# The last two states of a state-space scan in token halves, and the output in four tiles

## The chip, the cores and the metric

The kernel runs on the eight cores of one Trainium2 chip, the same program on each, with no traffic between the cores. The time is the device time of the slowest core in microseconds (us). Two executions of one kernel are compared by the median of several runs.

## The reference

Two layers with residuals over x of shape 2 x 2048 x 256; each core takes 512 tokens of one sequence.

```python
x = x + ssm(layernorm(x), ...)     # 16 states per channel
x = x + moe(layernorm(x), ...)     # 8 experts, top 2, and a shared expert

# ssm: xc = silu(causal_conv(x)); delta = softplus(xc Wd + bd); B, C = xc Wb, xc Wc
h = exp(A * dt) * h + dt * xt * bt          # scan over tokens, for each of 16 states
y = sum over n of h[n] * c[n]
out = (y * sigmoid(x Wg + bg)) Wo + bo

# moe: share = squared sigmoid score of the two chosen experts, 0 for the others
out = sum over e of share[e] * square(relu(x Wup[e])) Wdown[e]
out = out + square(relu(x Wsup)) Wsdown     # the shared expert, in float32
```

## The kernel before

Channels lie on the partitions (two blocks of 128, `DH` = 2), tokens on the free axis. A core first folds the 1536 tokens ahead of its own into a start state, then scans its own 512 tokens for each of `N` = 16 states in turn (units "own"). For one state n: ScalarE makes the decays (`decay`), GpSimd or TensorE the inputs, VectorE scans (`scan`, line 1145, one instruction per channel block), then h is multiplied by a broadcast row of C (`weigh`, VectorE line 1160 or GpSimd line 682; states 0, 2, 4, 7, 10 and 13 belong to GpSimd), and TensorE adds the product onto `yacc` in two PSUM banks by an identity matmul (`sum_state`, line 1467). The weighed product lies in a ring of two buffers (`P_RING` = 2), so state n may be weighed only after the sum of state n - 2; a scanned state lies in a ring of three.

State 15 alone is cut into two halves of 256 tokens (`token_parts`): VectorE scans half 0, weighs it, scans half 1, weighs it. Then for the halves j = 0, 1 of the tokens: gate (`yg`, line 1201), output projection on TensorE (line 1512 bias, 1519 products), residual (1206), LayerNorm statistics (1211, 1214; ScalarE's logarithm and exponential at 905, 907; shift 1219), normalising (ScalarE 911 for half 0, VectorE 1230 for half 1), transposes on TensorE (1310, 1528), copies to `xn2T` (float32) and `xb` (bfloat16) (913, 914, 1232, 916). Between these TensorE runs a few "fills", matmuls of zeros that keep it active (`fill`, line 1474; `LAST_FILL`, `CHAIN_FILL`).

The feed-forward part on TensorE, in program order: scores of half 0, transposes of half 1, first expert's up-projection of half 0, scores of half 1, the same of half 1, the shared expert's up-projection over all 512 tokens (`shared_up`, 1547), then for seven steps `expert_up(e + 1)` (1564) and `expert_down(e)` (1576). The shared expert's down-projection (`shared_down`, 1554) of token tiles 0 and 1 stands behind step e = 2, that of tiles 2 and 3 ahead of the last `expert_down`. ScalarE does the relu (925, 930) and the shared square (932), VectorE routes (1245 to 1266), squares (`square`, 1273) and adds each expert's tile, times its share, to `fin` (1280; shared tiles 1286). Every engine works its queue in program order; each wait is on a counted semaphore. The output `fin` is stored by SyncE in two pieces of 256 KB (line 606), each after its second tile is complete.

Of the kernel before, what the change touches and what calls it, by code (L numbers as in the profile page):

```python
# [26 lines left out]
P = 128  # L27
# [112 lines left out]
def build(nc, x, small, rows, w_front, w_gate, w_tail, w_up, w_down, out, sizes):  # L140
# [24 lines left out]
    with ExitStack() as ctx:  # L165
# [120 lines left out]
        turned = wk[:, 2:4].rearrange("p j (h t) -> p j h t", h=DH)  # L286

        attn = slot[0].rearrange("p i (k d) -> p (i k) d", d=D)

        up_banks = wk[:, 0:HM]  # L290
# [4 lines left out]
        def down_tile(e, k):  # L295

            return tile_of((6, 7, 1, 2)[k] if e == E - 1 else (4 if e % 2 == 0 else 6) + k // 2, k)

        def shared_tile(k):
            return tile_of((3, 3, 3, 0)[k], k)  # L300
# [5 lines left out]
        SHARED_AT = 2  # L306
        sums = [(0, k) for k in range(KT)]
        for i in range(1, E - 1):
            sums += [(i, k) for k in range(KT)]
            if i == SHARED_AT:  # L310
                sums += [("shared", 0), ("shared", 1)]
# [64 lines left out]
        down_mm, sh_down_mm, summed, half_stored = (sem(s) for s in ("down_mm", "sh_down_mm", "summed", "half_stored"))  # L376
# [161 lines left out]
        assert N - 1 not in POOL_C  # L538
# [9 lines left out]
        def _(sp):  # L548
# [55 lines left out]
            for j in range(2):  # L604
                sp.wait_ge(summed, sums_after(E - 1, 2 * j + 1))
                sp.dma_start(out.rearrange("(k p) d -> p k d", p=P)[:, 2 * j:2 * j + 2, :], fin[:, 2 * j:2 * j + 2, :]).then_inc(half_stored, 16)
            for c in range(NCH):
                sp.wait_ge(bc_stored[c], 16)
            sp.wait_ge(half_stored, 2 * 16)
# [98 lines left out]
        def _(act):  # L708
# [193 lines left out]
            for j in range(2):  # L902
# [5 lines left out]
                if j == 0:  # L908
                    act.wait_ge(shift2_made, 1)
                    for k in range(2):  # L910
                        s.activation(xn2[:, k, :], x1[:, k, :], ACT.Identity, bias=shift2[:, k:k + 1], scale=rstd2[:, k:k + 1]).then_inc(normed2, 1)
            act.wait_ge(xn2_turned, 1)
            s.copy(xn2T[:, :, 0:2 * P], turned[:, 0]).then_inc(xn2_copied, 1)
            s.copy(xb[:, :, 0:2 * P], turned[:, 0]).then_inc(xb_made, 1)
            act.wait_ge(xn2_copied_v, 1)
            s.copy(xb[:, :, 2 * P:], xn2T[:, :, 2 * P:]).then_inc(xb_made, 1)
# [3 lines left out]
            def relu_of(e):  # L920
                if e >= 2:
                    act.wait_ge(squared, e - 1)
                for i, part in enumerate((slice(0, HM - 1), slice(HM - 1, HM))):
                    act.wait_ge(up_mm, 2 * e + i + 1)
                    s.activation(hr[:, e % 2, part], wk[:, part, :], ACT.Relu).then_inc(relu_h, 1)  # L925

            relu_of(0)
            for j in range(HM):
                act.wait_ge(sh_up_mm, j + 1)
                s.activation(shr[:, j, :], shared_banks[j], ACT.Relu).then_inc(sh_relu, 1)  # L930
                act.wait_ge(sh_relu, j + 1)
                s.activation(shr[:, j, :], shr[:, j, :], ACT.Square).then_inc(sh_squared, 1)
            for e in range(1, E):
                relu_of(e)


        @block.vector
        def _(dve):
# [195 lines left out]
            def scan(n, part=slice(0, CH)):  # L1134
                q = FIRST_OWN + n
                dec, inp = operands(q)
                if part.start == 0:
                    wait_operands(q)
                    if n >= H_RING:
                        dve.wait_ge(*weighted(n - H_RING))  # L1140
                else:
                    dve.wait_ge(half_scanned, 1)
                for h in range(DH):
                    first = h_first[:, h, n:n + 1] if part.start == 0 else hb[:, n % H_RING, h, part.start - 1:part.start]
                    last = v.tensor_tensor_scan(hb[:, n % H_RING, h, part], both(dec)[:, h, part], both(inp)[:, h, part],  # L1145
                                                first, ALU.mult, ALU.add)
                last.then_inc(used if part.stop == CH else half_scanned, 1)

            def weigh(n, part=slice(0, CH)):
# [5 lines left out]
                if part.stop == CH:  # L1155
                    dve.wait_ge(used, FIRST_OWN + n + 1)
                else:
                    dve.wait_ge(half_scanned, 1)
# [24 lines left out]
            for n in range(N):  # L1183
                if n + 1 < N and maker[FIRST_OWN + n + 1] == "dve":
                    make_input(FIRST_OWN + n + 1)
                if n < N - 1:
                    scan(n)
                    if n >= WEIGH_LAG:
                        weigh(n - WEIGH_LAG)
            for n in range(N - 1 - WEIGH_LAG, N - 1):  # L1190
                weigh(n)
            for part in token_parts(N - 1):
                scan(N - 1, part)
                weigh(N - 1, part)


            dve.wait_ge(gate_made, 1)
            for j in range(2):
                two = slice(2 * j * P, 2 * (j + 1) * P)
                dve.wait_ge(y_summed, N + j)  # L1200
# [20 lines left out]

            residual(0)
            statistics2(0)
            residual(1)
            make_shift2(0)
# [7 lines left out]

            step = [0]
# [40 lines left out]
            def add_expert(e, k, told):  # L1275

                dve.wait_ge(down_mm, told)
                if e > 0:
                    dve.wait_ge(summed, last_sum(e, k))
                v.scalar_tensor_tensor(out=fin[:, k, :], in0=down_tile(e, k), scalar=share[:, k, e:e + 1],  # L1280
                                       in1=fin[:, k, :] if e > 0 else x1[:, k, :], op0=ALU.mult, op1=ALU.add).then_inc(summed, 1)

            def add_shared(k):
                dve.wait_ge(sh_down_mm, max(k, 1))
                dve.wait_ge(summed, last_sum("shared", k))
                v.tensor_tensor(fin[:, k, :], shared_tile(k), fin[:, k, :], ALU.add).then_inc(summed, 1)
# [3 lines left out]
            for e in range(E - 1):  # L1290
# [5 lines left out]
                if e == SHARED_AT:  # L1296
                    for k in (0, 1):
                        add_shared(k)
# [7 lines left out]
        def _(pe):  # L1306
# [153 lines left out]
            def sum_state(n):  # L1460

                made, count = weighted(n)
                for j, part in enumerate(token_parts(n)):
                    pe.wait_ge(made, count + j)
# [38 lines left out]
            for n in range(N - SUM_LAG, N):  # L1503
# [6 lines left out]
            for k in range(KT):  # L1510
                for h in range(DH):
                    t.matmul(attn[:, k, h * P:(h + 1) * P], half_b[:, h:h + 1].broadcast_to([DH * 2 * N, P]), boT,
                             start=(k % 2 == 0 and h == 0), stop=False, skip_group_check=True)
            fill(spare, CHAIN_FILL["gated"])
            pe.wait_ge(tail_loaded, 2 * 16)
            for k in range(KT):
                pe.wait_ge(gated, k // 2 + 1)
                for h in range(DH):
                    last = t.matmul(attn[:, k, :], yg[:, h, k * P:(k + 1) * P], WoT[:, h, :], start=False, stop=(h == DH - 1),
                                    skip_group_check=True)  # L1520
                if k % 2:
                    last.then_inc(attn_mm, 1)
# [8 lines left out]
            def score(j):  # L1531

                pe.wait_ge(xn2_copied_v if j else xn2_copied, 1)
                pe.wait_ge(x1_made, 2)
# [6 lines left out]

            fill(spare, CHAIN_FILL["xn2"])
            turn_xn2(0)
            fill(spare, CHAIN_FILL["second"])
            def shared_up(j):
                for h in range(DH):
                    last = t.matmul(shared_banks[j], suT[:, h, j * P:(j + 1) * P], xn2T[:, h, :], start=(h == 0), stop=(h == DH - 1))  # L1547
# [11 lines left out]
            def expert_up(e, part=slice(0, CH)):  # L1559
                for j in range(HM):  # L1560
                    if e > 0 and j != 1:
                        pe.wait_ge(relu_h, 2 * e - 1 + (j == HM - 1))
                    for h in range(DH):
                        last = t.matmul(up_banks[:, j, part], wuT[:, e, h, j * P:(j + 1) * P], xb[:, h, part], start=(h == 0),  # L1564
# [15 lines left out]
            score(0)  # L1580
            turn_xn2(1)
            pe.wait_ge(expert_loaded, E * 16)
            pe.wait_ge(xb_made, 1)
            expert_up(0, slice(0, CH // 2))
            score(1)
            pe.wait_ge(xb_made, 2)
            expert_up(0, slice(CH // 2, CH))
            shared_up(0)
            pe.wait_ge(score_exp, 1)
            shared_up(1)  # L1590
            shared_up(2)
            for e in range(E - 1):
                expert_up(e + 1)
                if e < 2:
                    pe.wait_ge(sh_relu, e + 1 if e == 0 else HM)
                expert_down(e)
                if e == SHARED_AT:
                    pe.wait_ge(sh_squared, HM)
                    shared_down((0, 1))
            pe.wait_ge(summed, sums_after("shared", 1))  # L1600
            pe.wait_ge(relu_h, 2 * E - 1)
# [69 lines left out]
```

## Time and profile before

| | us |
|---|---|
| median of 3 runs | 240.55 (238.61 to 245.15) |
| the profiled execution | 240.17 |
| its span, slowest core (6) | 238.4 |
| spans of the eight cores | 231.5 to 238.4 |
| TensorE, VectorE, ScalarE, GpSimd busy | 203.0, 188.4, 151.4, 109.6 |

The span runs from the first to the last instruction of a core; the run's time is 1.77 us longer. Busy times are sums over the whole span, over stages with different limits.

### The profile page before, as it was taken

The numbers are of one execution on the slowest core, as the hardware profiler recorded it, in microseconds if no ns is written. First come the engines' busy times: TensorE is split into PE (matmuls) and PEld (weight loads), VectorE is DVE, ScalarE is ACT, GpSimd is POOL, SyncE is SP. The second block draws the span as 40 slices with busy tenths as digits, with TensorE's granted clock in tenths as the row PEclk, the third lists the DMA queues.
The fourth block names the chain that finished last, engine by engine and source line by source line (L and its number), as shares of the span: only waits on it lengthen the run. The fifth ranks groups of instructions, "written<-read, shape, count | busy, mean of one in ns | idle before, by whom it ended". The sixth has DMA issues, their size and how long they took to land.

```text
span 238.4 us, 3376 instructions; the slowest of 8 cores (231.5 to 238.4 us)
## 1 busy us (share of the span) xinstructions
PE 203.0 (85%) x1096; PEld 140.2 (59%) x1096; DVE 188.4 (79%) x360; ACT 151.4 (63%) x232; POOL 109.6 (46%) x75
## 2 busy tenths in 40 slices
PE   8689274899899799949998898899768989999993
PEld 3242132367566583337797887698547865557672
DVE  3885669548987995898959889999999956648794
ACT  2486558596997699884999996842453005773550
POOL 1103200849922157709989937997993200000000
PEclk9999859599999999997999999999999999999999
DMA  4900243059899179453346450232040000000002
GB/s 140 299 12 0 73 70 88 14 81 143 120 125 150 21 137 291 88 98 88 92 99 125 186 129 8 80 96 37 7 44 3 0 0 0 0 4 1 0 3 88
DMA packets 8545, 18.11 MB, mean 76 GB/s; under 512 B 1104, under 2 KB 3664, under 8 KB 8400
## 3 DMA queue, kind: packets, MB, share of 16 engines
q1 hardware_dynamic: 6944, 14.47, 25.1%
q0 software_dynamic: 1152, 3.15, 9.4%
q10 hardware_dynamic: 432, 0.29, 0.4%
q8 instruction: 9, 0.15, 0.2%
q14 instruction: 8, 0.07, 0.1%
HBM read 20.26 MB, written 0.79 MB: 88 GB/s over the span
## 4 chain that ended last, share of the span: by engine, by line
PE 50%; DVE 15%; issue 11%; ACT 10%; DMA 6%; POOL 6%; ACTq 0%; DVEq 0%; POOLq 0%; SPq 0%
PE banks L1432 15%; DVE xin L1145 6%; PE banks L1352 5%; PE banks L1362 5%; PE banks L1467 4%; PE banks L1564 4%; PE banks L1576 4%; POOL ring L670 2%; PE banks L1310 2%; DMA Bb<-bc_far 2%; DMA small_s<-small 2%; PE banks L1554 2%; PE banks L1547 2%; DMA Bb<-bc_own 2%; ACT banks L887 2%
## 5 line engine op out<-in xcount | busy, mean ns | idle before, releaser
L1432 PEld LDWEIGHTS banks<-diag,uT 128*128 128x128 f32 x496 | 59.1, 196 | 11.9 <-issue 10.5
L1432 PE MATMUL banks<-diag,uT 128*128 128x128 f32 x496 | 60.8, 281 | 6.2 <-DVE ring L1130 5.5
L1130 DVE SCALAR_TENSOR_TENSOR ring<-banks,ring 128x1024 f32<-128x1024 f32 x32 | 38.0, 1221 | 9.0 <-ACT ring L883 3.6
L670 POOL TENSOR_TENSOR ring<-u,Bb 128x1024 f32<-128x1024 f32 x12 | 28.2, 2372 | 15.8 <-DMA Bb<-bc_far 14.4
L1467 PE MATMUL banks<-xn,ident 128*128 128x256 f32 x128 | 30.3, 383 | 2.8 <-POOL xn L682 1.7
L1467 PEld LDWEIGHTS banks<-xn,ident 128*128 128x128 f32 x128 | 23.9, 190 | 7.8 <-POOL xn L682 3.1
L887 ACT ACTIVATE banks<-delta_own,negA 128x512 f32<-128x512 f32 x20 | 13.0, 682 | 20.7 <-DVE xin L1145 20.7
L1127 DVE SCALAR_TENSOR_TENSOR ring<-banks,ring 128x512 f32<-128x512 f32 x32 | 20.5, 685 | 6.2 <-PE banks L1432 3.7
L623 POOL TENSOR_SCALAR_AFFINE_SELECT diag<-BT 128x512 f32<-128x512 f32 (+1 forms) x17 | 14.9, 881 | 20.4 <-ACT BT L797 15.6
L673 POOL TENSOR_TENSOR ring<-u_own,Bb 128x1024 f32<-128x1024 f32 x10 | 23.5, 2368 | 0.3 <-issue 0.3
L1145 DVE TENSOR_TENSOR_SCAN xin<-banks,h_first,ring 128x512 f32<-128x512 f32 (+1 forms) x20 | 23.3, 1210 | 0.0
L637 POOL TENSOR_TENSOR u<-delta,xc 128x512 f32<-128x512 f32 x6 | 9.6, 1600 | 22.5 <-DVE delta L1003 22.5
L682 POOL TENSOR_TENSOR xn<-xin,xc 128x1024 f32<-128x1024 f32 x6 | 14.1, 2355 | 10.2 <-PE banks L1467 5.1
L883 ACT ACTIVATE banks<-R,negA 128x1024 f32<-128x1024 f32 x16 | 17.3, 1107 | 2.2 <-DVE ring L1130 2.2
L925 ACT ACTIVATE xc<-banks 128x1024 bf16<-128x1024 f32 (+1 forms) x16 | 12.1, 806 | 9.6 <-PE banks L1564 8.4
L1362 PE MATMUL banks<-xc,wf 128*128 128x512 f32 x32 | 17.7, 679 | 0.0
L883 ACT ACTIVATE ring<-R,negA 128x1024 f32<-128x1024 f32 x16 | 17.5, 1138 | 0.0
L1352 PE MATMUL banks<-xpT,gate 128*128 128x512 f32 x24 | 13.2, 701 | 2.4 <-ACT xpT L748 2.4
L1145 DVE TENSOR_TENSOR_SCAN xin<-ring,h_first,banks 128x512 f32<-128x512 f32 x12 | 14.6, 1261 | 0.0
L1280 DVE SCALAR_TENSOR_TENSOR u<-banks,share,u 128x256 f32<-128x256 f32 x28 | 12.1, 477 | 2.0 <-PE banks L1576 1.4
L1160 DVE TENSOR_TENSOR xn<-xin,banks 128x1024 f32<-128x1024 f32 (+1 forms) x11 | 12.1, 1104 | 0.4
L1474 PE MATMUL banks<-still 128*128 128x512 bf16 x40 | 11.1, 422 | 1.1 <-DVE still L940 1.1
(153 smaller groups left out, 337.4 us busy)
## 6 DMA issues: line engine op xcount, KB each, us to landing
Bb<-bc_far SPq DMA_DIRECT2D x8, 512.0 KB, 5.2
wuT<-w_up POOLq DMA_DIRECT2D x4, 384.0 KB, 8.8
wdT<-w_down POOLq DMA_DIRECT2D x4, 384.0 KB, 10.3
xc<-bc_own SPq DMA_DIRECT2D x6, 256.0 KB, 7.1
Bb<-bc_own SPq DMA_DIRECT2D x3, 512.0 KB, 4.0
xpT<-w_tail SPq DMA_DIRECT2D x1, 1032.0 KB, 9.5
xin<-x SPq DMA_DIRECT2D x2, 512.0 KB, 8.3
Bb<-bc_near SPq DMA_DIRECT2D x2, 512.0 KB, 4.8
```

The source lines that it names most:

```text
L623: g.affine_select(out=dst, in_=values, compare_op=ALU.is_equal, fill=0.0, base=0, pattern=[[0, count], [-1, P]], channel_multiplier=1).the ...
L670: g.tensor_tensor(sum_in_sbuf(q), u[:, h, a:b], row, ALU.mult).then_inc(input_pool, 1)
L673: g.tensor_tensor(both(sum_in_sbuf(q)), src, row.unsqueeze(1).broadcast_to([P, DH, CH]), ALU.mult).then_inc(input_pool, 1)
L883: last = s.activation(dst, R[:, h, a:b], ACT.Exp, scale=negA[:, h, n:n + 1])
L887: last = s.activation(both(dst)[:, i], src, ACT.Exp, scale=negA[:, i, n:n + 1])
L1127: last = v.scalar_tensor_tensor(out=both(drop)[:, i], in0=both(keep)[:, i], scalar=1.0, in1=both(drop)[:, i], op0=ALU.mult, op1=ALU.mult, ...
L1130: last = v.scalar_tensor_tensor(out=drop, in0=keep, scalar=1.0, in1=drop, op0=ALU.mult, op1=ALU.mult, accum_out=acc[:, 1, h, n:n + 1])
L1145: last = v.tensor_tensor_scan(hb[:, n % H_RING, h, part], both(dec)[:, h, part], both(inp)[:, h, part], first, ALU.mult, ALU.add)
L1352: last = t.matmul(result("conv", c, h), conv_diag[:, h * TAPS + k, :], src, start=(k == 0), stop=(k == TAPS - 1))
L1362: last = t.matmul(result("z", c, o), WdT[:, h, o * P:(o + 1) * P], xc[:, c, h], start=False, stop=(h == DH - 1))
L1432: last = t.matmul(sum_in_psum(q)[:, col:col + P], uT[:, a // P + k, i * P:(i + 1) * P], diag[:, d % DIAGS, k * P:(k + 1) * P], start=True, ...
L1467: last = t.matmul(yacc[:, i, h], ident[:], weighed(n)[:, h, i * CH // 2:(i + 1) * CH // 2], start=(n == 0 and h == 0), stop=False, skip_gr ...
```

## The change

- `HALVED` = 2: states 14 and 15 are both cut into token halves. VectorE's new order: scan 14 and 15 half 0; weigh 14 and 15 half 0; scan 14 half 1; gate half 0; scan 15 half 1; weigh 14 half 1; residual and statistics of half 0; weigh 15 half 1; shift of half 0; gate half 1; residual and statistics of half 1; then as before.
- TensorE: both states' sums of half 0, projection of half 0, both sums of half 1, transposes of half 0, projection of half 1, first expert and shared up-projection of half 0, transposes of half 1, scores of half 0, shared down-projection of tiles 0 and 1, scores of half 1, first expert and shared up-projection of half 1, then the seven steps without the shared part.
- ScalarE: relu and square of the shared expert by halves, those of half 0 ahead of the scores.
- The shared tiles 0 and 1 are added first on VectorE, ahead of the routing. PSUM banks are reassigned for this: the projection and the transposes take the banks of `yacc`.
- All fills behind the states are set to 0.
- The output goes in four tiles of 128 KB, tiles 0 and 2 from SyncE, tiles 1 and 3 from ScalarE's queue.

```diff
-LAST_FILL = (2, 0, 0)
-CHAIN_FILL = {"gated": 0, "xn2": 6, "second": 2}
+LAST_FILL = (0, 0, 0)
+CHAIN_FILL = {"gated": 0, "xn2": 0}
+HALVED = 2
...
-            return (slice(0, CH),) if n < N - 1 else (slice(0, CH // 2), slice(CH // 2, CH))
+            return (slice(0, CH),) if n < N - HALVED else (slice(0, CH // 2), slice(CH // 2, CH))
...
+            for k in (0, 2):
+                sp.wait_ge(summed, sums_after(E - 1, k))
+                sp.dma_start(out[k * P:(k + 1) * P, :], fin[:, k, :]).then_inc(tile_stored, 16)
...
+            inverse_std2(1)
+            for j in range(HM):
+                shared_square(j, 0, first)
             act.wait_ge(xn2_copied_v, 1)
-            s.copy(xb[:, :, 2 * P:], xn2T[:, :, 2 * P:]).then_inc(xb_made, 1)
+            s.copy(xb[:, :, second], xn2T[:, :, second]).then_inc(xb_made, 1)
...
+            for k in (1, 3):
+                act.wait_ge(summed, sums_after(E - 1, k))
+                act.dma_start(out[k * P:(k + 1) * P, :], fin[:, k, :]).then_inc(tile_stored, 16)
...
+            first, second = token_parts(N - 1)
+            for n in range(N - HALVED, N):
+                scan(n, first)
+            for n in range(N - HALVED - WEIGH_LAG, N - HALVED):
+                weigh(n)
+            for n in range(N - HALVED, N):
+                weigh(n, first)
+            scan(N - 2, second)
+            gate_states(0)
+            scan(N - 1, second)
+            weigh(N - 2, second)
             residual(0)
             statistics2(0)
+            weigh(N - 1, second)
+            make_shift2(0)
+            gate_states(1)
             residual(1)
-            make_shift2(0)
             statistics2(1)
             make_shift2(1)
...
+            for n in range(N - HALVED, N):
+                sum_state(n, (0,))
+            fill(banks[:, 1], CHAIN_FILL["gated"], start=False)
+            project_out(0)
+            for n in range(N - HALVED, N):
+                sum_state(n, (1,))
...
+            fill(spare, CHAIN_FILL["xn2"])
+            turn_xn2(0)
+            project_out(1)
             pe.wait_ge(expert_loaded, E * 16)
             pe.wait_ge(xb_made, 1)
-            expert_up(0, slice(0, CH // 2))
+            pe.wait_ge(xn2_copied, 1)
+            expert_up(0, first)
+            for j in range(HM):
+                shared_up(j, 0, first)
+            turn_xn2(1)
+            score(0)
+            pe.wait_ge(sh_squared, HM)
+            pe.wait_ge(xn2_copied_v, 1)
+            shared_down((0, 1))
             score(1)
             pe.wait_ge(xb_made, 2)
-            expert_up(0, slice(CH // 2, CH))
-            shared_up(0)
-            pe.wait_ge(score_exp, 1)
-            shared_up(1)
-            shared_up(2)
+            expert_up(0, second)
+            for j in range(HM):
+                shared_up(j, 1, second)
```

## Rows read from the trace of the kernel before

**Rows 1.** The cores view: span and mean granted TensorE clock.
```profile
core 6: 238.4 us, clock 0.964
```

**Rows 2.** Windows view, core 6: PE, PEld, DVE, ACT, POOL busy; PEclk; DMA.
```profile
175.00:184.00 9.00, 7.78 (x42) 6.09 (x40) 9.00 (x9) 3.62 (x6) 5.15 (x4) 1.00 0.23 24
...
198.00:204.00 6.00, 5.40 (x39) 3.76 (x38) 2.63 (x10) 3.35 (x8) 0.00 (x0) 1.00 0.00 0
...
220.00:234.00 14.00, 14.00 (x93) 9.61 (x92) 11.66 (x25) 6.05 (x8) 0.00 (x0) 1.00 0.01 1
```

**Rows 3.** The timeline, core 6, last two states: start, busy us, engine, line, instruction.
```profile
183.62 2.35 POOL L682 TENSOR_TENSOR xn<-xin,xc 128x1024 f32<-128x1024 f32 x1 [3.59 <-PE banks L1467]
...
183.88 2.44 DVE L1145 TENSOR_TENSOR_SCAN xin<-ring,h_first,banks 128x512 f32<-128x512 f32 x2
...
186.41 4.58 PE L1467 MATMUL banks<-xn,ident 128*128 128x256 f32 x20
...
187.59 1.39 DVE L1145 TENSOR_TENSOR_SCAN xin<-banks,h_first,ring 128x256 f32<-128x256 f32 x2
...
189.11 0.69 DVE L1160 TENSOR_TENSOR xn<-xin,banks 128x512 f32<-128x512 f32 x1
...
191.23 0.69 DVE L1160 TENSOR_TENSOR xn<-xin,banks 128x512 f32<-128x512 f32 x1
```

**Rows 4.** The timeline, core 6, from the second gate to the copies.
```profile
193.15 0.69 DVE L1201 TENSOR_TENSOR u<-banks,gate 128x512 f32<-128x512 f32 x1 [0.62 <-PE banks L1467]
...
193.59 3.72 PE L1519 MATMUL banks<-xpT,u 128*128 128x256 f32 x16
...
195.62 0.69 DVE L1206 TENSOR_TENSOR R<-banks,xin 128x512 f32<-128x512 f32 x1 [1.78 <-PE banks L1519]
...
197.01 0.30 DVE L1214 BATCH_NORM_AGGREGATE mv<-bnst 128x2 f32<-128x6 f32 x2
...
197.34 0.69 DVE L1206 TENSOR_TENSOR R<-banks,xin 128x512 f32<-128x512 f32 x1
...
199.88 0.74 DVE L1230 TENSOR_SCALAR R<-R,rstd,shift 128x256 f32<-128x256 f32 x2
...
200.24 0.59 ACT L914 CAST xc<-banks 128x512 bf16<-128x512 f32 x1
```

**Rows 5.** The chain of waits, core 6, to the last expert: start, us, what.
```profile
201.46 0.50 PE banks L1310 x4
...
202.73 1.06 PE banks L1537 x8
...
203.79 0.67 PE banks L1564 x6
...
204.46 5.15 PE banks L1547 x12
...
209.61 1.29 PE banks L1564 x6
...
217.71 2.59 PE banks L1554 x12
...
230.90 2.61 PE banks L1554 x12
```

**Rows 6.** The timeline, core 6: routing, shared relu, first square.
```profile
204.05 0.18 DVE L1245 TENSOR_SCALAR score_e<-score_e 128x32 f32<-128x32 f32 x1 [1.38 <-ACT score_e L918]
...
206.22 0.60 ACT L930 ACTIVATE xc<-banks 128x512 f32<-128x512 f32 x1 [0.43 <-PE banks L1547]
...
206.95 0.95 DVE L1273 TENSOR_TENSOR uT<-xc 128x1536 bf16<-128x1536 bf16 x1
```

**Rows 7.** DMA issues: queue, count, size of each, median us to landing.
```profile
out<-u SPq DMA_DIRECT2D x2, 256.0 KB, 2.5
...
bc_near<-bcT SPq DMA_DIRECT2D x1, 64.0 KB, 1.6
```

**Rows 8.** The windows view, core 2, TensorE alone: busy time, clock, DMA.
```profile
202.00:204.00 2.00, 2.00 (x8) 0.50 0.00 0
```

More of the change, by code:

```diff
@@ L285, in build @@
         yacc = work.rearrange("p j (h t) -> p j h t", h=DH)
[L286 to L290 removed]
+        turned = yacc
+        attn = work.rearrange("p i (k d) -> p (i k) d", d=D)
+        up_bank = lambda j: banks[:, (2, 3, 0)[j]]
         score_bank = banks[:, 5]
@@ L295, in down_tile @@
         def down_tile(e, k):
-            return tile_of((6, 7, 1, 2)[k] if e == E - 1 else (4 if e % 2 == 0 else 6) + k // 2, k)
+            return tile_of((6, 7, 2, 3)[k] if e == E - 1 else (4 if e % 2 == 0 else 6) + k // 2, k)
         def shared_tile(k):
-            return tile_of((3, 3, 3, 0)[k], k)
+            return tile_of((1, 1, 1, 0)[k], k)
         def tiles_down(e):
             return ((0,), (1,), (2,), (3,)) if e == E - 1 else ((0, 1), (2, 3))
[L306 to L311, printed above, removed]
+        sums = [("shared", 0), ("shared", 1)] + [(i, k) for i in range(E - 1) for k in range(KT)]
         sums += [("shared", 2), ("shared", 3)] + [(E - 1, k) for k in range(KT)]
@@ L534, in token_parts @@
         def token_parts(n):
-            return (slice(0, CH),) if n < N - 1 else (slice(0, CH // 2), slice(CH // 2, CH))
-        assert N - 1 not in POOL_C
+            return (slice(0, CH),) if n < N - HALVED else (slice(0, CH // 2), slice(CH // 2, CH))
+        assert all(n not in POOL_C for n in range(N - HALVED, N))
         def weighted(n):
@@ L899, in _, with inverse_std2 @@
                 decay(q)
-            for j in range(2):
+            def inverse_std2(j):
                 two = slice(2 * j, 2 * j + 2)
@@ L1189, in _, with gate_states @@
                         weigh(n - WEIGH_LAG)
[L1190 to L1198, printed above, removed]
+            def gate_states(j):
                 two = slice(2 * j * P, 2 * (j + 1) * P)
-                dve.wait_ge(y_summed, N + j)
+                dve.wait_ge(gate_made, 1)
+                dve.wait_ge(y_summed, N + HALVED * j)
                 v.tensor_tensor(yg[:, :, two], yacc[:, j], gate[:, :, two], ALU.mult).then_inc(gated, 1)
@@ L1232, in _, with add_shared @@
             v.tensor_copy(xn2T[:, :, 2 * P:], turned[:, 1]).then_inc(xn2_copied_v, 1)
+            def add_shared(k):
+                dve.wait_ge(sh_down_mm, max(k, 1))
+                if last_sum("shared", k):
+                    dve.wait_ge(summed, last_sum("shared", k))
+                v.tensor_tensor(fin[:, k, :], shared_tile(k), fin[:, k, :] if last_sum("shared", k) else x1[:, k, :], ALU.add).then_inc(summed, 1)
+            for k in (0, 1):
+                add_shared(k)
             step = [0]
@@ L1277, in add_expert @@
                 dve.wait_ge(down_mm, told)
-                if e > 0:
+                if last_sum(e, k):
                     dve.wait_ge(summed, last_sum(e, k))
                 v.scalar_tensor_tensor(out=fin[:, k, :], in0=down_tile(e, k), scalar=share[:, k, e:e + 1],
[L1281 to L1286, printed above, removed]
+                                       in1=fin[:, k, :] if last_sum(e, k) else x1[:, k, :], op0=ALU.mult, op1=ALU.add).then_inc(summed, 1)
             square(0)
@@ L1502, in _, with project_out @@
                         sum_state(n - SUM_LAG)
-            for n in range(N - SUM_LAG, N):
+            def project_out(j):
+                pe.wait_ge(gated, j + 1)
+                pe.wait_ge(tail_loaded, 2 * 16)
+                for k in (2 * j, 2 * j + 1):
+                    for h in range(DH):
+                        t.matmul(attn[:, k, h * P:(h + 1) * P], half_b[:, h:h + 1].broadcast_to([DH * 2 * N, P]), boT,
+                                 start=(k % 2 == 0 and h == 0), stop=False, skip_group_check=True)
+                for k in (2 * j, 2 * j + 1):
+                    for h in range(DH):
+                        last = t.matmul(attn[:, k, :], yg[:, h, k * P:(k + 1) * P], WoT[:, h, :], start=False, stop=(h == DH - 1),
+                                        skip_group_check=True)
+                last.then_inc(attn_mm, 1)
+            for n in range(N - SUM_LAG, N - HALVED):
                 fill(banks[:, 1], LAST_FILL[n - N], start=False)
                 sum_state(n)
+            for n in range(N - HALVED, N):
[4 more added lines that the diff above has]
+                sum_state(n, (1,))
             pe.wait_ge(used, FIRST_OWN + N)
             spare = banks[:, 7]
[L1510 to L1522, printed above, removed]
             def turn_xn2(j):
@@ L1540, in score, with shared_up @@
                     last.then_inc(score_mm, 1)
[L1542 to L1545, printed above, removed]
+            def shared_up(j, i, part):
+                if i == 1:
+                    pe.wait_ge(sh_relu, j + 1)
                 for h in range(DH):
-                    last = t.matmul(shared_banks[j], suT[:, h, j * P:(j + 1) * P], xn2T[:, h, :], start=(h == 0), stop=(h == DH - 1))
+                    last = t.matmul(shared_banks[j][:, part], suT[:, h, j * P:(j + 1) * P], xn2T[:, h, part], start=(h == 0), stop=(h == DH - 1))
                 last.then_inc(sh_up_mm, 1)
@@ L1563, in expert_up @@
                     for h in range(DH):
-                        last = t.matmul(up_banks[:, j, part], wuT[:, e, h, j * P:(j + 1) * P], xb[:, h, part], start=(h == 0),
+                        last = t.matmul(up_bank(j)[:, part], wuT[:, e, h, j * P:(j + 1) * P], xb[:, h, part], start=(h == 0),
                                         stop=(h == DH - 1))
```

66 lines of the change are left out of this document (32 added, 34 removed).

## The prediction

> **What bounds the kernel now.** I read the cores view first: all eight cores run the same program, the slowest is core 6 [rows 1], and every other row is from it unless I say so. Then the windows view, to see which engine fills which stretch. Up to 184 us VectorE has no idle time at all (9.00 of 9.00 us): the state loop is VectorE's. From 220 us TensorE is busy 14.00 of 14.00 us: the expert loop is TensorE's [rows 2]. Between them lies a serial chain, and the timeline shows its order. VectorE scans state 14 whole, then state 15 in two halves, each half followed by its weighing [rows 3]. Then come two gates, the output projection, LayerNorm and the transposes [rows 4]. The chain of waits from there to the end is TensorE line by line: transposes, scores, first expert, 5.15 us of the shared expert's up-projection, and then the loop [rows 5]. So the time after 184 us is (a) how long the chain keeps TensorE from its feed-forward matmuls, plus (b) those matmuls, plus (c) the last store. The change can only act on (a) and (c), since the matmuls stay.
>
> **Step 1: VectorE's part of the chain.** Nothing moves before 183.88, where the scan of state 14 starts. A whole scan (two instructions) is 2.44 us and two halves are 2 x 1.39 = 2.78 us [rows 3], so splitting costs 0.34 us there.
>
> The Trainium skill, page "VectorE: DVE Perf Modes", section on the TRN2 errata, states that a VectorE instruction pays a fixed latency however few elements it has, 58 cycles from SBUF and 120 from PSUM, so that small tiles pay it more often. By its figures the two extra scan instructions would cost an estimated 0.1 to 0.25 us instead of 0.34; this rule speaks against the change, and the rows agree and ask for slightly more.
>
> The new order, with the durations of [rows 3]:
> - Scans of half 0 of states 14 and 15: 183.88 + 2 x 1.39 = 186.66. Weighing 14, 0.69 as a half takes: 187.35.
> - Weighing 15, half 0, writes the buffer that state 13 used, so it waits for TensorE's sum of state 13. That cannot begin before POOL has weighed 13, at 183.62 + 2.35 = 185.97. Before, two fills stood ahead and the sums started at 186.41; without them I take 186.05. Eight passes at 4.58/20 = 0.23 give 187.9, and the word of it reaches VectorE at about 188.05. So VectorE stalls about 0.7 us, a wait that the old order did not have, and weighing 15 ends at 188.75.
> - Scan of 14, half 1, to 190.1, then gate 0, 0.69, to 190.8. The sums it needs follow a weighing by the 1.23 us between 191.92, its end, and 193.15, the gate [rows 3, 4], so they are there at 189.98.
> - The projection of half 0: about 0.35 us to wake and add the bias, then 2.03 us (193.59 to 195.62) [rows 4]. The residual starts at 193.2 instead of 195.62: half 0 gains 2.4 us.
> - Meanwhile VectorE scans 15, half 1, and weighs 14, half 1, until 192.8 (190.8 + 1.39 + 0.69, less the overlap of the two), and stalls 0.4 us. The residual to the end of the statistics is 1.69 us (195.62 to 197.31 [rows 4]), to 194.9. Only now does it weigh 15, half 1, ending at 195.5 instead of 191.92: **3.6 us later**, because it is queued behind the residual and its statistics, and sum, gate 1 and projection 1 all wait for it.
> - Gate 1 starts 1.23 us after, 196.75, and ends 197.45; projection 1 as above: TensorE is free at 199.65, residual 1 starts at 199.8 instead of 197.34. Half 1 loses 2.5 us.
> - Half 0 needs 5.21 us from its residual to the second copy's end (195.62 to 200.83) [rows 4]: 193.2 + 5.2 = 198.4, hidden under projection 1.
>
> **Step 2: TensorE from 199.65.** What used to be idle or filled while half 1 was normalised now holds half 0's work. First expert's half 0.67, shared up half 0 5.15/2 = 2.6 [rows 5]: 202.9. Half 1 is normalised 3.28 us after its residual (197.34 to 200.62) [rows 4]: 203.1, so a stall of 0.2. Transposes 0.50, score 1.06 [rows 5]: 204.65. ScalarE must by then have finished three relu and square pairs of 256 columns. Ahead of them in its queue stands the deviation of half 1, which waits for residual 1 and its statistics (199.8 + 1.69) and takes 0.6 more: 202.1. Full ones take 0.60 each [rows 6]; between 0.30 and 0.60 I take 0.42 with the gap, nearer to the lower end since the columns halve: 6 x 0.42 = 2.5, done at 204.65. Shared down of two tiles 2.59: 207.25. Score, first expert half 1, shared up half 1: 1.06 + 0.67 + 2.6, so the loop begins at 211.6. Before, it began at 209.61 but still held those 2.59 us of shared down [rows 5]: 212.20. **Gain 0.6 us.** It is small because TensorE had only about 2 us of idle and fills there; half 0's earlier start is paid for by half 1's later one.
>
> Bounds: if ScalarE's half pairs cost as much as whole ones, 6 x 0.60 = 3.6, shared down starts at 205.7 and the gain is -0.5. If the 0.7 and 0.4 us stalls of step 1 vanish, everything behind moves up and the gain is 0.6 + 1.1 = 1.7.
>
> **Step 3: the loop.** From 209.61 to 230.90 less 2.59 us it is 18.70 us for seven experts [rows 5]; nothing in it changes but two additions moved ahead of the routing. They cost nothing there, because VectorE waits for the scores anyway. The cover that gets thin is the routing: 2.90 us from its first step to the first square, whose own 0.95 us follow [rows 6]. It starts at 208.35 + 0.25 and the square ends at 212.45; the first down-projection wants it at 211.6 + 1.29 = 212.9. That leaves 0.45 us where there were 3.0 (207.90 against 210.90). If routing is later than that, the excess is lost one for one.
>
> **Step 4: the store.** 256 KB land in 2.5 us, 64 KB took 1.6 us at best [rows 7]. The last store is now 128 KB, bounded by 1.6 and 2.5; I take 2.1 since three other stores are under way, a gain of 0.4 (0 to 0.9). ScalarE's queue holds nothing else then.
>
> The Trainium skill, page "DMA: Bandwidth & Descriptors", section "Issuing engines are not separate DMA queues", states that DMAs from all queues share the same 16 engines and that a second queue saves only issue time. By that the second queue by itself would be worth nothing, and the 0.4 us would have to come from the smaller last piece; no run here shows it yet.
>
> **Sum.** The profiled execution took 240.17 us (span 238.4 and 1.77 around it): 240.17 - 0.6 - 0.4 = 239.2. The median of the runs shown, 240.55, lies 0.38 above it, so I name 239.4.
>
> **Rivals.**
> - *The clock falls* (the other side). All fills of the chain go. Core 2 kept the fills and still shows a granted clock of 0.50, the 1.2 GHz level, just behind its transposes and scores [rows 8], while core 6 has 1.00 in its windows [rows 2]. In the new order TensorE idles from 190.0 to 190.9 and from 194.1 to 195.6. If the clock falls there, projection 1 and shared up run at half speed: with 3 us at 1.2 GHz, 1.5 to 1.7 us are lost straight on the path, which gives 240.9. From 1.0 us lost the change is a loss. For it: no fill is left to bridge these spells, and the second of them is new. Against it: these spells are short and between them are dense sums and projections.
> - *The queue order eats it.* The wait for the sum of 13, weighing 15 behind the residual, or late routing are each 0.5 us longer than worked out. Two of them cost the whole 1.0: 240.2. For it: VectorE is a single file and half 1 already starts 2.5 us late. Against it: all durations are from rows of the same shapes.
> - *More comes off.* The stalls of step 1 shrink and the store gains its 0.9: 240.17 - 1.2 - 0.9, 238.1. Against it: POOL's 185.97 is fixed.
> - *Nothing happens.* A halved order of which TensorE's sum is unchanged: that is the lower end of the second.
>
> **How the numbers follow.** My forecast 0.55 (238.6 to 240.0), clock 0.20 (240.5 to 241.3), queue order 0.13 (240.2), more 0.12 (238.1). The range takes in all four cases with the far end of each cut: 237.8 to 241.2. A measurement of this kernel tells about 2% from no change, 4.8 us; no case reaches it on either side, so what is left there is for what I have not seen: faster 0.03, within 0.93, slower 0.04.
>
> **What would show it.** In the changed kernel: VectorE idle about 0.7 us before weighing 15, half 0; residual 0 about 2.4 us earlier and residual 1 about 2.5 us later, each counted from the start of the scan of state 14 (11.7 and 13.5 us into the chain before, 9.3 and 15.9 after); no idle on TensorE above 0.3 us from projection 1 to the loop; the loop's begin 27.7 us after that start; the last store landing in about 2.1 us. A granted clock below 1.00 behind 190 us would speak for the first rival, an idle TensorE ahead of the first down-projection for the second.

## Result and profile after

The changed kernel took 238.85 us (median of 20 runs; the kernel before 240.0 in 20 runs beside it). The ratio is 0.9934 with a 95% interval of 0.9905 to 0.9962: faster by 0.4 to 0.9%, less than the 2% from which on a kernel is called faster. Every ratio here is taken over the executions in the faster of the chip's two states alone, so it is not the quotient of the medians, and a run without enough of them has none. The forecast of 239.4 us was 0.55 us too high, and the time lies in the range. The same 0.55 us lies between its starting point, 240.55 (a median of three runs), and the 240.0 of twenty.

The cores view of the changed kernel:

```profile
core 6: 236.3 us, clock 0.964
...
core 1: 236.2 us, clock 0.955
```

Against [rows 1] the span of core 6 fell by 2.1 us. That is not all the change. In this execution the scan of state 14 began at 182.77 us, before at 183.88 [rows 3]: 1.11 us are from work ahead of it, which the change does not touch, and that start differs by several us between the cores of one execution (177.2 to 183.9 before, 177.3 to 182.9 after). From the scan to the end of the span it is 238.4 - 183.88 = 54.52 before and 236.3 - 182.77 = 53.53 after: **0.99 us**, against 1.0 in the sum. All times below are counted in this way, from the start of the scan of state 14 ("+").

Windows of core 6, cut at the scan, at the end of projection 1 and in the loop (PE, PEld, DVE, ACT, POOL busy, clock, DMA):

```profile
174.00:182.70 8.70, 7.67 (x41) 5.98 (x40) 8.70 (x8) 3.43 (x6) 4.84 (x3) 1.00 0.21 25
182.70:198.70 16.00, 13.12 (x62) 9.84 (x63) 10.96 (x21) 3.10 (x7) 2.16 (x1) 1.00 0.00 1
198.70:210.00 11.30, 11.22 (x69) 9.96 (x67) 6.49 (x31) 5.85 (x15) 0.00 (x0) 1.00 0.01 1
219.00:232.00 13.00, 12.95 (x84) 8.92 (x84) 11.94 (x25) 6.05 (x8) 0.00 (x0) 1.00 0.01 1
```

The ends are as in [rows 2]: VectorE full ahead of the chain, TensorE full in the loop. New is the third row: from projection 1 on TensorE is busy 11.22 of 11.30 us, where before fills and waits stood; that it would not idle above 0.3 us there was one of the signs named.

The timeline of core 6, the part that answers to [rows 3] and [rows 4]:

```profile
179.29 2.45 DVE L1152 TENSOR_TENSOR_SCAN xin<-banks,h_first,ring 128x512 f32<-128x512 f32 x2
...
181.66 1.19 DVE L1167 TENSOR_TENSOR xn<-xin,banks 128x1024 f32<-128x1024 f32 x1
...
182.51 2.35 POOL L677 TENSOR_TENSOR xn<-xin,xc 128x1024 f32<-128x1024 f32 x1 [3.65 <-PE banks L1482]
182.77 1.37 DVE L1152 TENSOR_TENSOR_SCAN xin<-ring,h_first,banks 128x256 f32<-128x256 f32 x2
183.13 5.74 PE L1482 MATMUL banks<-xn,ident 128*128 128x256 f32 x24
184.06 1.36 DVE L1152 TENSOR_TENSOR_SCAN xin<-banks,h_first,ring 128x256 f32<-128x256 f32 x2
...
185.35 0.66 DVE L1167 TENSOR_TENSOR xn<-xin,banks 128x512 f32<-128x512 f32 x1
187.00 0.69 DVE L1167 TENSOR_TENSOR xn<-xin,banks 128x512 f32<-128x512 f32 x1 [1.00 <-PE banks L1482]
...
188.98 0.69 DVE L1201 TENSOR_TENSOR u<-banks,gate 128x512 f32<-128x512 f32 x1
...
192.09 0.69 DVE L1206 TENSOR_TENSOR R<-banks,xin 128x512 f32<-128x512 f32 x1 [0.54 <-PE banks L1528]
...
193.71 0.69 DVE L1167 TENSOR_TENSOR xn<-xin,banks 128x512 f32<-128x512 f32 x1
...
194.45 1.13 PE L1482 MATMUL banks<-xn,ident 128*128 128x256 f32 x4 [1.54 <-DVE xn L1167]
...
196.76 1.99 PE L1528 MATMUL banks<-xpT,u 128*128 128x256 f32 x8
...
198.79 0.69 DVE L1206 TENSOR_TENSOR R<-banks,xin 128x512 f32<-128x512 f32 x1 [2.41 <-PE banks L1528]
```

Residual 0 starts at 192.09, +9.32; residual 1 at 198.79, +16.02. Before they stood at +11.74 and +13.46 [rows 4]. Half 0 gains 2.4 us and half 1 loses 2.6, and the row of 193.71, weighing 15 half 1 right behind half 0's statistics, is where half 1 loses them.

The chain of waits from there, which answers to [rows 5]:

```profile
199.41 2.59 PE banks L1565 x12
202.00 0.51 PE banks L1323 x4
...
203.39 2.83 PE banks L1572 x12
206.22 0.79 PE banks L1556 x8
207.01 0.67 PE banks L1582 x6
207.68 2.59 PE banks L1565 x12
...
229.02 2.73 PE banks L1572 x12
```

The shared expert's up-projection (line 1565) now lies in two halves around the transposes, and the down-projection of tiles 0 and 1 (line 1572) ahead of the loop. Routing and the first square, as in [rows 6], from the timeline:

```profile
207.28 0.18 DVE L1266 TENSOR_SCALAR score_e<-score_e 128x32 f32<-128x32 f32 x1 [0.26 <-ACT score_e L925]
...
210.17 0.95 DVE L1294 TENSOR_TENSOR uT<-xc 128x1536 bf16<-128x1536 bf16 x1
...
211.41 1.47 PE L1594 MATMUL banks<-wdT,uT 128*128 128x256 bf16 x12
```

The square ends at 211.12 and the first down-projection starts at 211.41 (211.57 in the chain): the cover has shrunk from 3.0 us to 0.3 to 0.45 and still holds. The DMA issues of the store, as in [rows 7]:

```profile
out<-u SPq DMA_DIRECT2D x2, 128.0 KB, 2.2
out<-u ACTq DMA_DIRECT2D x2, 128.0 KB, 2.2
```

### The profile page after: what moved, and what is told of

Same layout as the page of the kernel before. It is cut to its first block, busy times and chain, and to the rows that moved or that the text cites. A ratio compares the mean times of both kernels' runs of the same rounds, so it can differ in the third digit from the quotient of the medians.

```text
span 236.3 us, 3389 instructions; the slowest of 8 cores (230.6 to 236.3 us)
## 1 busy us (share of the span) xinstructions
PE 201.2 (85%) x1094; PEld 141.6 (60%) x1098; DVE 188.1 (80%) x363; ACT 152.2 (64%) x238; POOL 109.7 (46%) x75
## 4 chain that ended last, share of the span: by engine, by line
PE 51%; DVE 14%; issue 12%; DMA 9%; ACT 6%; POOL 6%; SPq 0%; DVEq 0%; POOLq 0%; ACTq 0%
PE banks L1445 15%; PE banks L1482 6%; PE banks L1365 6%; PE banks L1375 5%; DMA Bb<-bc_far 5%; PE banks L1582 4%; PE banks L1594 4%; DVE xin L1152 4%; POOL ring L665 2%; PE banks L1572 2%; PE banks L1565 2%; DMA xin<-x 2%; PE banks L1323 2%; DMA Bb<-bc_own 2%; PE banks L1528 2%
## 5 line engine op out<-in xcount | busy, mean ns | idle before, releaser
L1301 DVE SCALAR_TENSOR_TENSOR u<-banks,share,u 128x256 f32<-128x256 f32 x30 | 13.0, 479 | 2.1 <-issue 1.2
L1152 DVE TENSOR_TENSOR_SCAN xin<-ring,h_first,banks 128x512 f32<-128x512 f32 (+1 forms) x12 | 13.5, 1171 | 0.0
L1594 PE MATMUL banks<-wdT,uT 128*128 128x256 bf16 x96 | 11.8, 273 | 0.0
```

Source lines behind the costliest of these rows:

```text
L1594: last = t.matmul(down_tile(e, k), hq[:, e % 2, j, k * P:(k + 1) * P], wdT[:, e, j, :], start=(j == 0 and k == told[0]), stop=False, skip_ ...
```

## Experiments

Whole times scatter by about 0.4% here, more than most of these edits move. So each run is read from its trace too, on all eight cores: the start of a row in the timeline of a core minus the start of the scan of state 14 on that core. On cores with an undisturbed clock these agree within 0.05 us. "Half clock" counts the cores of the profiled execution on which the granted clock fell to 0.50, the 1.2 GHz level, between the gates and the loop; a second number is theirs. The last two columns are the last addition's end and what lies between it and the end of the span (least and most of the eight cores); the span is read to the hundredth there. Why this stretch is longer on some cores than on others is not known.

| run | residual 0 | residual 1 | first expert | addition | span end behind it | half clock |
|---|---|---|---|---|---|---|
| before | 11.75 | 13.48 | 17.91 | 51.64; 53.33 | 2.68 to 3.49 | 2 |
| changed | 9.32 | 16.02 | 15.82 | 50.99 | 2.26 to 2.91 | 0 |
| e1_weigh_ahead | 9.32 | 15.68; 17.33 | 15.48; 17.13 | 50.64; 52.29 | 2.26 to 2.40 | 3 |
| e2_two_stores | 9.32 | 16.02 | 15.82 | 50.98 | 2.69 to 3.55 | 0 |
| e3_one_queue | 9.32 | 16.02 | 15.82 | 50.98 | 2.49 to 3.02 | 0 |
| e4_whole14 | 10.96 | 17.67; 18.80 | 17.47; 18.60 | 52.64; 53.77 | 2.25 to 2.63 | 7 |
| e5_before_four | 11.73 | 13.46 | 17.90 | 51.63; 53.30 | 2.26 to 3.19 | 2 |
| e6_before_nofill | 11.74 | 13.46 | 17.91 to 19.13 | 54.54 to 56.21 | 2.69 to 2.83 | 8 |
| e7_weigh_ahead_fill | 9.32 | 15.68 | 15.48 | 50.64 | 2.26 to 2.40 | 0 |
| e8_split | 9.32 | 14.99 | 14.93 | 50.01 | 2.26 to 3.07 | 0 |
| e9_ring3 | 8.92 | 15.63 | 15.43 | 50.59 | 2.25 to 2.92 | 0 |
| e10_changed | 9.32 | 16.02 | 15.82 | 50.99 | 2.26 to 3.05 | 0 |
| e11_split | 9.32 | 14.99 | 14.93 | 50.02 | 2.25 to 2.85 | 0 |
| e12_split_ring3 | 8.92 | 14.59 | 14.53 | 49.61 | 2.26 to 3.12 | 0 |

**e1_weigh_ahead: is half 1's late weighing what holds TensorE?**

```diff
             weigh(N - 2, second)
+            weigh(N - 1, second)
             residual(0)
             statistics2(0)
-            weigh(N - 1, second)
```

> The changed kernel with one line moved: VectorE weighs state 15, half 1, ahead of the residual and statistics of half 0 instead of behind them. Theory (half 1's late weighing holds projection 1, and projection 1 sets when TensorE is free): VectorE waits 0.54 us for projection 0 just there, so the 0.69 us cost residual 0 only about 0.15 us; the weighing comes 2.1 us earlier, gate 1 about 1.0 us earlier (it is queued behind the shift of half 0), projection 1 and the loop 1.0 us earlier, the span 1.0 us shorter than the changed kernel's; ratio to the kernel before about 0.989. Rival (half 0's path sets the loop's begin): 0.15 us later or no difference, ratio 0.993 to 0.994.

Ratio 0.9958 (0.9919 to 0.9996). Residual 0 stayed at +9.32; the weighing fitted into VectorE's wait, so it did not even cost the 0.15 us that the theory allowed for. But projection 1 came only 0.34 us earlier, and on three cores 1.3 us later. Timeline of core 6:

```profile
193.92 1.89 PE L1482 MATMUL banks<-xn,ident 128*128 128x256 f32 x8
...
197.35 0.84 PE L1323 MATMUL banks<-ident,R 128*128 128x128 f32 x4 [1.54 <-ACT R L915]
...
198.12 0.40 PE L1524 MATMUL banks<-bT,half_b 64*128 64x128 bf16 x4
```

TensorE's sums end at 195.81, gate 1 at 196.49 + 0.69 = 197.18, but projection 1 (198.12) stands in TensorE's queue behind the transposes of half 0, which wait 1.54 us for ScalarE's normalising. On the three cores the clock fell behind this wait and the four transposes that follow it. Core 1, TensorE's windows:

```profile
188.00:189.00 1.00, 0.10 (x1) 1.00 0.00 0
...
191.00:192.00 1.00, 1.00 (x3) 0.50 0.03 8
```

Projection 1 there took 3.64 us instead of 1.99. So the theory held for half 1 and failed for what stands next in the queue, and the clock, a rival of the prediction, appeared for the first time in the new order.

**e2_two_stores and e3_one_queue: what is the store worth?** e2 puts back the two pieces of 256 KB, e3 issues the four tiles from one queue (the edit shown).

```diff
-            for k in (0, 2):
+            for k in range(KT):
                 sp.wait_ge(summed, sums_after(E - 1, k))
                 sp.dma_start(out[k * P:(k + 1) * P, :], fin[:, k, :]).then_inc(tile_stored, 16)
...
-            for k in (1, 3):
-                act.wait_ge(summed, sums_after(E - 1, k))
-                act.dma_start(out[k * P:(k + 1) * P, :], fin[:, k, :]).then_inc(tile_stored, 16)
```

> The changed kernel with the output stored as before, two pieces of 256 KB from SyncE. Theory: the last piece is larger and lands 0.3 to 0.4 us later, nothing else moves: ratio to the kernel before about 0.995, last landing 2.5 us instead of 2.2. Rival (the store's tail is a fixed time whatever the size): the same as the changed kernel, 0.9934. Rival (the store is all of the gain): 1.000.

> The changed kernel with all four tiles of 128 KB stored from SyncE. Theory: each issue takes 0.39 us and the tiles come 0.41 us apart, so nothing queues and all queues use the same engines: the same as the changed kernel, ratio 0.993 to 0.994, last landing 2.2 us. Rival (the second queue counts): 0.2 to 0.4 us longer, ratio 0.995.

Ratios 0.9946 (0.9909 to 0.9983) and 0.9947 (0.9911 to 0.9983), too wide to tell from the changed kernel's. The table tells: the additions end at the same +50.98, and behind them the least of eight cores is 2.69 us with two pieces, 2.49 with four from one queue, 2.26 with four from two. The smaller piece is worth about 0.20 us and the second queue 0.23; "the same as the changed kernel" was wrong for e3. Its issues, by the line's view (core 0):

```profile
L601 SPq DMA_DIRECT2D out<-u x4: 337/434/447, 232.7 to 234.0; - x4
```

The last issue starts at 234.0, though the last addition there ended at 182.83 + 50.98 = 233.81. One issue holds the queue for up to 0.45 us and the tiles come 0.39 us apart (starts of the last four additions), so the fourth is late by 0.2 us. The second queue saves issue time, which is what the Trainium skill says of it (page "DMA: Bandwidth & Descriptors", section "Issuing engines are not separate DMA queues"), and the trace agrees: issue time, and here it was not nothing.

**e4_whole14: is halving state 14 worth it?**

```diff
-HALVED = 2
+HALVED = 1
...
-            scan(N - 2, second)
...
-            weigh(N - 2, second)
```

> The changed kernel with state 14 scanned and weighed whole, state 15 alone in halves, the rest of the new order kept. Theory: gate 0 has to wait for the whole sum of state 14 and comes 1.6 us later, and with the new order residual 0, the weighing of half 1 and projection 1 follow it, so the loop begins 1.6 us later: ratio to the kernel before about 1.000. Rival (the halving of state 14 matters little, the reordered feed-forward part makes the gain): ratio 0.993.

Ratio 1.0095 (1.0057 to 1.0132): 0.6 to 1.3% slower than the kernel before, within the 2%. On the one core with full clock the addition ends at +52.64, 1.65 us later than in the changed kernel, as the theory had it. Gate 0 waits for the whole sum of state 14 (timeline of core 3):

```profile
186.23 2.86 PE L1480 MATMUL banks<-xn,ident 128*128 128x256 f32 x12 [0.75 <-DVE xn L1167]
...
189.20 0.69 DVE L1201 TENSOR_TENSOR u<-banks,gate 128x512 f32<-128x512 f32 x1 [2.42 <-PE banks L1480]
...
194.67 1.13 PE L1480 MATMUL banks<-xn,ident 128*128 128x256 f32 x4 [2.40 <-DVE xn L1167]
...
197.18 2.97 PE L1526 MATMUL banks<-xpT,u 128*128 128x256 f32 x8
```

The other seven cores, core 3 among them, lost 1.13 us more to the clock: TensorE waited 2.40 us for the weighing of half 1, and projection 1 then took 2.97 us instead of 1.99. The core that kept its clock (core 4) had the same wait of 2.40 us, so the wait alone does not decide. The rival is refuted: without the halving the new order lies 1.00 us behind the kernel before even at full clock (52.64 against 51.64). The halving with the old order of the feed-forward part was not tried.

**e5_before_four: the store alone.** The kernel before with the four stores of the diff and nothing else.

> The kernel before with the new store alone: four tiles, 0 and 2 from SyncE, 1 and 3 from ScalarE. Counted from the scan of state 14 and as means over the eight cores, the last addition ends at 51.64 us on the cores whose clock stays, and the span ends 2.97 us behind the addition. Theory (a smaller last piece lands sooner, and two queues keep the pieces apart): the addition stays at 51.64, the span ends 2.3 to 2.4 us behind it; ratio to the kernel before 0.997. Rival (the two queues only matter together with the new order): 2.9 us.

The additions ended where they did before (+51.63), and behind them lay 2.26 us at the least (on cores 4 to 7 alike) instead of 2.68: 0.42 us, in the old order too. The other four cores had 2.99 to 3.19, as in other runs some cores do. The run gave no ratio.

**e6_before_nofill: are the fills idle time?**

```diff
-LAST_FILL = (2, 0, 0)
-CHAIN_FILL = {"gated": 0, "xn2": 6, "second": 2}
+LAST_FILL = (0, 0, 0)
+CHAIN_FILL = {"gated": 0, "xn2": 0, "second": 0}
```

> The kernel before with all fills behind the states set to 0. Theory of the clock (the low-work stretch of TensorE in the chain lets the granted clock fall to 0.50, and the fills only partly prevent it: 2 of 8 cores fell with them): residuals at 11.75 and 13.48 us from the scan of state 14 as before, but on four or more cores the shared up-projection runs slow and the last addition comes 1.7 us later, at 53.3 instead of 51.64; ratio 1.003 to 1.007. Rival (fills are idle time either way): 51.64 on six or more cores, ratio 1.000.

Ratio 1.0182 (1.0055 to 1.0310), its middle far above the 1.003 to 1.007 expected, though the interval reaches into them. The residuals stood where they were, and then the clock fell on all eight cores. TensorE's windows on core 1:

```profile
194.00:198.00 4.00, 2.92 (x14) 0.72 0.00 0
198.00:202.00 4.00, 4.00 (x21) 0.50 0.00 0
202.00:206.00 4.00, 4.00 (x9) 0.50 0.00 0
```

The additions ended 2.9 to 4.6 us later than with fills and full clock. The old order could not do without its fills.

**e7_weigh_ahead_fill: does bridging the wait hold the clock?** e1 with `CHAIN_FILL["xn2"]` at 6, that is six fills in the wait of 1.55 us.

> The kernel that weighs half 1 ahead of residual 0, with six fills of about 0.21 us put into TensorE's idle 1.55 us ahead of the transposes of half 0. Without them three of eight cores fell to half the clock in projection 1 (residual 1 at 17.3 instead of 15.7 us from the scan of state 14). Theory of the clock: no core falls, residual 1 at 15.7 us and the last addition at 50.65 on all eight, 0.35 us ahead of the changed kernel; ratio to the kernel before 0.989 to 0.992. Rival (the fall has another cause): two to four cores again at 17.3 and 52.3.

Ratio 0.9892 (0.9847 to 0.9937). No core fell (one profiled execution, against three of eight cores in one of e1), residual 1 at +15.68 and the addition at +50.64 on all eight. Timeline of core 1, the fills and projection 1 at full speed:

```profile
188.03 1.47 PE L1489 MATMUL banks<-still 128*128 128x512 bf16 x6
...
190.83 1.99 PE L1528 MATMUL banks<-xpT,u 128*128 128x256 f32 x8
```

**e8_split: take the wait away instead.** e1 with gate 1 ahead of the shift of half 0, and projection 1 in two token tiles.

```diff
-            make_shift2(0)
             gate_states(1)
+            make_shift2(0)
...
+            project_out(1, (0,))
             turn_xn2(0)
-            project_out(1)
+            project_out(1, (1,))
```

> The kernel that weighs half 1 ahead of residual 0, with gate 1 ahead of the shift of half 0 and with projection 1 cut in two token tiles, the first ahead of the transposes of half 0. Theory (projection 1 stood behind transposes that wait for half 0's normalising, which is why the earlier weighing brought 0.35 us and not 1.0): TensorE's idle 1.55 us shrinks to under 0.8, residual 1 at 14.6 to 14.8 us from the scan of state 14 instead of 16.02, first expert at 14.8 instead of 15.82, last addition at 49.9 to 50.1 instead of 50.99, no core falls to half the clock; ratio to the kernel before 0.987 to 0.990. Rival (half 0's copies on ScalarE set the begin of the first expert): first expert at 15.5, addition at 50.6.

Ratio 0.9885 (0.9808 to 0.9963); no core fell. TensorE's wait shrank to 0.90 us, not to under 0.8, and residual 1 came to +14.99, 0.2 us later than expected; the first expert came to +14.93 and the addition to +50.01, 0.98 us ahead of the changed kernel. Timeline of core 2, whose scan began at 185.01:

```profile
196.92 0.27 PE L1524 MATMUL banks<-bT,half_b 64*128 64x128 bf16 x2 [0.90 <-issue]
...
197.12 1.13 PE L1528 MATMUL banks<-xpT,u 128*128 128x256 f32 x4
198.09 0.60 PE L1323 MATMUL banks<-ident,R 128*128 128x128 f32 x4
...
198.83 1.13 PE L1528 MATMUL banks<-xpT,u 128*128 128x256 f32 x4
```

The first tile fills the time in which ScalarE normalises. Gate 1's new place and the two tiles were not tried apart.

**e9_ring3: are the stalls of step 1 worth what the bound said?**

```diff
-H_RING, P_RING = 3, 2
+H_RING, P_RING = 3, 3
```

> The changed kernel with a third buffer for weighed states, which takes away the wait of VectorE (1.00 us) ahead of weighing state 15, half 0. Theory of the prediction's bound (the stalls of step 1 move everything behind them): first expert at 14.8 us from the scan of state 14 instead of 15.82, last addition at 50.0 instead of 50.99. Rival (the wait is covered: TensorE adds states 13, 14 and 15 in one unbroken row behind GpSimd's weighing of 13, and gate 0 waits for that row): VectorE's idle time moves to gate 0, residual 0 stays at 9.2 to 9.3, first expert at 15.7 to 15.8, addition at 50.9 to 51.0; ratio to the kernel before as the changed kernel, 0.993.

Ratio 0.9894 (0.9840 to 0.9949). The wait went, and 0.40 us came off the addition, between the two theories. Timeline of core 2:

```profile
182.19 2.36 POOL L677 TENSOR_TENSOR xn<-xin,xc 128x1024 f32<-128x1024 f32 x1 [4.03 <-DVE xin L1152]
183.04 1.38 DVE L1152 TENSOR_TENSOR_SCAN xin<-ring,h_first,banks 128x256 f32<-128x256 f32 x2
...
183.41 3.62 PE L1482 MATMUL banks<-xn,ident 128*128 128x256 f32 x16
...
186.20 0.69 DVE L1167 TENSOR_TENSOR xn<-xin,banks 128x512 f32<-128x512 f32 x1
...
188.87 0.69 DVE L1201 TENSOR_TENSOR u<-banks,gate 128x512 f32<-128x512 f32 x1 [0.68 <-PE banks L1482]
```

0.68 us of the stall only moved to gate 0, which waits for TensorE's row of sums. A buffer more also let GpSimd start weighing 13 earlier, 0.85 us ahead of the scan of state 14 (182.19, 183.04) instead of 0.26 (182.51, 182.77 in the changed kernel). By the starts of the single matmuls on core 2 of both runs, the row of sums lies 0.15 us earlier from the second matmul of state 13 on and 0.39 us earlier from that of state 15 on. So some 0.15 of the 0.40 us comes from GpSimd, and only some 0.24 from the 1.00 us of stall that went.

**e10_changed, e11_split, e12_split_ring3: does a version with both edits gain more?** The changed kernel and e8 on one chip, then, on another, e8 with the third buffer.

> The changed kernel as it is, beside its next version on one chip: all cores keep the clock, first expert at 15.8 us from the scan of state 14, last addition at 51.0; ratio to the kernel before 0.990 to 0.996.

> The version with half 1 weighed ahead of residual 0, gate 1 ahead of the shift and projection 1 in two tiles, beside the changed kernel on one chip: first expert at 14.9, last addition at 50.0, 0.98 us ahead of the changed kernel; ratio to the kernel before 0.004 below that of the changed kernel. Rival (the slowest core is set by what lies ahead of state 14, and the gain drowns): the same ratio within 0.002.

> Both edits that brought something on top of the changed kernel: projection 1 in two tiles with the earlier weighing (0.98 us), and the third buffer for weighed states (0.40 us). Theory (the third buffer moves gate 0 and with it both halves, the other edit only half 1 behind it, so they add): residual 0 at 8.9 us from the scan of state 14, first expert at 14.5, last addition at 49.6, span end at 51.9; ratio to the kernel before 0.984 to 0.988. Rival (they overlap): addition at 50.0.

Ratios 0.9943 (0.9910 to 0.9976), 0.9858 (0.9802 to 0.9914) and 0.9889 (0.9853 to 0.9926). The stages repeat to 0.02 us, and the two edits add: 50.99 - 49.61 = 1.38 = 0.98 + 0.40. That e12 beats e11 is seen in the stages alone; by the ratios it is not told apart from e11 or e7, and its interval still overlaps that of e10. The ratio of e11 lies 0.0085 below that of e10, where 0.004 was expected; the two intervals are wide enough for either.

## Why the prediction held, and where it did not

- **Order of events.** Predicted in "+" times against measured: weighing 15 half 0 ends 4.87 against 4.92 (187.69); residual 0 9.32 against 9.32; weighing 15 half 1 ends 11.62 against 11.63; residual 1 15.92 against 16.02; the loop begins 27.7 against 27.34 on six of the cores (27.56 on the other two, core 6 among them, where a record of the first matmuls is missing).
- **Splitting a scan** was priced at 0.34 us and cost 0.21 by starts: the two half scans started 1.29 us apart (182.77, 184.06), and the weighing 1.29 after that (185.35), 2.58 instead of 2 x 1.39, since the tail of each overlaps the next; a whole scan took 2.37 in the same way (179.29 to 181.66). I took durations where starts count. The Trainium skill's 0.1 to 0.25 us (page "VectorE: DVE Perf Modes", section on the TRN2 errata) was nearer, and the trace agrees with it.
- **The stall ahead of weighing 15** was 1.00 us, not 0.7, for the same reason: VectorE arrived earlier and the sum of 13 did not. So the two misses cancel. The bound that took both stalls as worth 1.1 us behind them was wrong: e9 removed the one of 1.00 and got 0.40, some 0.24 of it from the stall.
- **Step 2 and 3.** Forecast 0.6 us; the addition ends 51.64 - 50.99 = 0.65 us earlier. The loop's begin gained 25.57 + 2.59 - 27.34 = 0.82, and 0.17 of it was lost in the loop, which step 3 took as unchanged: 0.09 of it in the last shared down-projection (2.69 us from its start to the next instead of 2.60, core 5), the rest in the steps of the experts. Why was not tried. The stall of 0.2 us ahead of the transposes did not come. ScalarE's pairs cost 0.72 us each instead of 0.84 and held up nothing, and the routing's cover was 0.3 to 0.45 as worked out.
- **Step 4.** Forecast 0.4; measured 2.68 - 2.26 = 0.42 by the least of the cores, and the same in e5 alone; the last store landed in 2.2 us where 2.1 was forecast. The step took all of it from the smaller piece, with the second queue by itself worth nothing; the second queue is half of it (0.23), so this term was right in its size and not in its parts.
- **The clock, the step that had the wrong sign.** I gave it 0.20 as a loss of the new order. In the changed kernel it fell on none of 8 cores, and on none of 24 in e2, e3 and e10, without a single fill behind the states. It was the *old* order that lost: two of eight cores with fills [rows 8], 1.69 us each (53.33 - 51.64), all eight without. My sum was made on core 6, which had kept its clock, so it holds the 1.07 us of the stages and the store (0.65 + 0.42) and leaves out what the change saves on a core that had fallen. The mean over all cores, scan to end, fell by 55.04 - 53.38 = 1.66 us, of which the undisturbed cores show some 1.1. The measured gain, 0.66% or about 1.6 us, suits this, but its interval, 0.9 to 2.3 us, holds the plain 1.07 too; that the falls make up the difference is not shown. And that the new order kept its clock was in part luck: my reason, short spells between dense sums, holds for e1 as well, where one instruction stood elsewhere and three of eight cores fell.
- **The queue-order rival** was real in kind: in the changed kernel half 1 waits behind half 0's statistics. Moving that weighing alone gave 0.34 us (e1), and 0.98 together with gate 1 and projection 1 (e8). It was already in the sum, so it cost nothing beyond it.

## What to carry to other kernels

When a serial chain is cut in two halves, find what is queued in front of the second half's last input on each engine in turn: moving one instruction helped by 0.34 us until the next engine's queue order was moved too, and then by 0.98. Price a fixed order by the starts of neighbouring instructions, not by their durations, and a stall by what the next consumer waits for, not by its length. Dense work in TensorE's wait can be worth more than its own time: in e8 it took the place of the fills that held the clock in e7.

## What the hardware showed

In this kernel the granted clock fell to 0.50, the 1.2 GHz level, behind short waits of TensorE, on some cores and not on others with the same rows; what decides between them is not known. In e1 it fell on three of eight cores behind one wait of 1.55 us followed by four transposes, and six fills of 1.47 us in all in that place held it on every core (e7). In e4 it fell on seven cores behind a wait of 2.40 us and stayed at 1.00 on the eighth behind the same wait. In the changed kernel a wait of 1.54 us followed by sums of 1.13 us left it at 1.00 on all cores. A fall cost 1.1 us (e4), 1.65 us (e1) and up to 4.6 us (e6).
